# Cross attention in float32: context in natural token order, one placing transfer a batch, loads spread over the groups

**Profile.** How to read it: one execution, slowest core, us unless ns; L and a number is a source line. 1 busy time by engine, 2 the same in 40 slices (tenths; PEclk the granted TensorE clock), 3 DMA queues, 4 the chain that set the end, 5 groups by cost and what they waited for, 6 DMA issues and landing times.

```text
span 248.2 us, 5011 instructions; the slowest of 8 cores (239.5 to 248.2 us)
## 1 busy us (share of the span) xinstructions
PE 231.4 (93%) x1670; PEld 174.1 (70%) x1670; DVE 144.1 (58%) x327; ACT 159.9 (64%) x759; POOL 100.2 (40%) x148
## 2 busy tenths in 40 slices
PE   6799999997989999299999999999999999996994
PEld 2699988786666766168668668668668668664763
DVE  0675812645875873458568777647647647657115
ACT  2567856998797881758698678568558558647000
POOL 5006025966553352043474464255255255255100
PEclk9999999999999999869999999999999999999999
DMA  5999940098377465944667555546546636647315
GB/s 139 293 306 320 320 149 4 3 226 218 62 194 221 139 159 170 271 81 101 189 195 213 173 168 144 149 133 169 142 119 171 158 105 173 157 127 210 80 51 211
DMA packets 23147, 41.04 MB, mean 165 GB/s; under 512 B 2961, under 2 KB 9387, under 8 KB 23122
## 3 DMA queue, kind: packets, MB, share of 16 engines
q1 hardware_dynamic: 18770, 27.93, 41.8%
q0 software_dynamic: 3632, 11.80, 16.1%
q10 hardware_dynamic: 720, 1.00, 1.4%
HBM read 18.96 MB, written 5.24 MB: 97 GB/s over the span
## 4 chain that ended last, share of the span: by engine, by line
PE 62%; DMA 12%; DVE 8%; ACT 6%; SPq 4%; POOL 4%; issue 2%; ACTq 0%; DVEq 0%
PE bank L717 24%; PE bank L671 18%; PE bank L704 6%; PE bank L687 6%; PE bank L608 5%; ACT probs L453 5%; DMA ctx_raw<-ctx 4%; PE bank L641 3%; DMA x_raw<-x 3%; DMA wo_raw<-wo 3%; POOL probs L355 3%; SPq L291 2%; DVE turned L548 2%; DMA probs_t<-turned 2%; SPq L283 2%
## 5 line engine op out<-in xcount | busy, mean ns | idle before, releaser
L453 ACT ACTIVATE probs<-bank,neg_max 128x77 f32<-128x77 f32 x320 | 100.1, 361 | 17.8 <-DVE neg_max L534 17.8
L355 POOL TENSOR_TENSOR probs<-probs,rsum 128x308 f32<-128x308 f32 x80 | 59.3, 742 | 100.6 <-DVE rsum L540 100.0
L717 PE MATMUL bank<-o_t,wo_split 128*128 128x512 f32 x300 | 74.8, 404 | 5.8 <-DVE wo_split L524 5.1
L453 ACT ACTIVATION_READ_ACCUMULATOR probs<-bank,neg_max 128x1 f32 x320 | 77.2, 241 | 0.0
L671 PE MATMUL bank<-x_split,wq_split 128*128 128x512 f32 x300 | 74.9, 402 | 0.0
L717 PEld LDWEIGHTS bank<-o_t,wo_split 128*128 128x128 f32 x300 | 57.7, 195 | 21.2 <-DVE o_t L554 6.9
L671 PEld LDWEIGHTS bank<-x_split,wq_split 128*128 128x128 f32 x300 | 55.0, 188 | 14.9 <-issue 1.7
L548 DVE STREAM_TRANSPOSE turned<-probs 128x384 f32<-128x384 f32 x80 | 45.4, 569 | 28.7 <-POOL probs L355 28.3
L534 DVE TENSOR_REDUCE neg_max<-bank 128x4 f32<-128x308 f32 x80 | 32.6, 469 | 25.2 <-PE bank L687 25.1
L469 ACT ACTIVATE o_t<-bank 128x512 fp32r<-128x512 f32 x20 | 12.2, 609 | 36.7 <-PE bank L704 36.7
L687 PEld LDWEIGHTS bank<-keys,queries 32*128 32x128 f32 x640 | 19.7, 186 | 13.7 <-issue 13.7
(11 more groups left out here) (32 smaller groups left out, 121.3 us busy)
## 6 DMA issues: line engine op xcount, KB each, us to landing
probs_t<-turned SPq DMA_DIRECT2D x80, 192.0 KB, 3.5
x_raw<-x POOLq DMA_DIRECT2D x15, 256.0 KB, 4.0
tile_out<-x POOLq DMA_DIRECT2D x15, 256.0 KB, 3.2
out<-tile_out POOLq DMA_DIRECT2D x15, 256.0 KB, 2.4
weights_raw<-wk SPq DMA_DIRECT2D x8, 320.0 KB, 9.0
weights_raw<-wq SPq DMA_DIRECT2D x5, 320.0 KB, 9.6
wo_raw<-wo SPq DMA_DIRECT2D x5, 320.0 KB, 7.1
x_raw<-x SPq DMA_DIRECT2D x5, 256.0 KB, 9.4
```

What stands on the lines that cost most here:

```text
L355: nc.gpsimd.tensor_tensor(tiles_of(h), tiles_of(h), rsum[:, n % 2, h, :].unsqueeze(2).to_broadcast([P, QT, N_TXT]), ALU.mult).then_inc(pro ...
L453: last = nc.scalar.activation(tiles_of(h)[:, t, :], bank(h)[:, t * N_TXT:(t + 1) * N_TXT], ACT.Exp, bias=neg_max[:, n % 2, h, t:t + 1], ac ...
L717: last = nc.tensor.matmul(bank_at, wo_s[:, w, c, k * P:(k + 1) * P], o_t[b % 2][:, c, o, :], start=c == 0 and i == 0, stop=c == CC - 1 and ...
```

**Old kernel.**

| what | before |
|---|---|
| median of 3 runs | 248.32 us (247.78 to 249.07) |
| profiled execution, its own time | 250.04 us |
| span of its slowest core (core 5) | 248.2 us |
| spans of cores 0 to 7 | 246.3, 240.8, 240.6, 245.4, 239.5, 248.2, 240.5, 245.6 us |
| granted clock of cores 0 to 7 | 0.984, 0.999, 1.000, 0.986, 1.000, 0.986, 1.000, 0.986 |
| core 5, 95 to 110 us | granted clock 0.78, TensorE busy 9.94 of 15.00 us |
| TensorE busy, core 5 | 231.4 us (93%) |
| VectorE, ScalarE, GpSimd busy | 144.1, 159.9, 100.2 us |
| key projections on TensorE (L608) | busy 17.7 us, idle before 2.2, of it 1.7 for ScalarE |
| waits of TensorE for moved probabilities | 1.4 us, once |
| wait of ScalarE for wo itself | 2.2 us, once |

**Task.**

```python
B, S, C, CA, HEADS, HD, N_TXT = 32, 512, 640, 1024, 20, 32, 77
q = heads(x @ to_q_w)                        # x: 32 x 512 x 640
k, v = heads(ctx @ to_k_w), heads(ctx @ to_v_w)   # ctx: 32 x 77 x 1024
p = softmax(q @ k.T / sqrt(HD))              # per head, 512 x 77
out = merge(p @ v) @ to_out_w + to_out_b + x
```

**Modification.** The context keeps its own token order. Each batch gets 78 columns in the split context (the last is zero), the values of every third token form a tile of 104 rows (26 of each batch), and one transfer a batch puts them into token order. The turned probabilities use the same order, so 26 rows are moved instead of 32. The zeroing of values goes, and the zeroing of the pad columns comes. Two loads of wo go ahead of the placing transfers, the others between the moves of later groups. The second batch's x is loaded by the sync queue instead of GpSimd. ScalarE's split of wo no longer waits for placed values; VectorE's does, and does its share for chunks 0 and 1 a group earlier. Residuals are loaded one a group. Key chunks 0 to 2 go pass by pass.

```diff
+TR = -(-N_TXT // KB)
+NP = KB * TR
+TILE = B * TR
+TOKP = B * NP
+KEYS_BY_PASS = 3
...
-X_LOAD = {0: [(1, 0), (1, 1), (1, 2)], 1: [(1, 3), (1, 4)]}
-X_LOAD.update({first + i: ...})
+X_LOAD = {first + i: ...}
 X_SPLIT = {p + 1: chunks for p, chunks in X_LOAD.items()}
+X_SPLIT.update({1: [(1, 0), (1, 1), (1, 2)], 2: [(1, 3), (1, 4)]})
...
+            return ctx_s[:, a, k, :].rearrange("p (b n) -> p b n", n=NP)[:, :, 0:N_TXT]
...
-            return probs[:, h, :, :].rearrange("p t (k q) -> p t k q", q=SQ)
+            return probs[:, h, :, :].rearrange("p t (q k) -> p t k q", k=KB)
...
 def place_values(b, columns, moved):
-    for k in range(KB):
-        rows = REST if k == KB - 1 else SQ
-        sp.dma_start(values[k:k + KB * (rows - 1) + 1:KB, b, columns],
-                     v_tokens[b * rows:(b + 1) * rows, k, columns]).then_inc(moved, DMA)
+    sp.dma_start(values[:, b, columns], v_tokens[b * TR:(b + 1) * TR, :, columns]).then_inc(moved, DMA)
...
-  turned[n % 2][i * SQ:(i + 1) * SQ, :, :, :, :].rearrange("p k h t q -> p k (h t q)"))\
+  turned[n % 2][i * SQ:i * SQ + TR, :, :, :, :].rearrange("p k h t q -> p k (h t q)"))\
...
+                for c in range(CC):
+                    sp.wait_ge(x_low, c + 1)
+                    load_x(sp, 1, c)
                 move_probs(0)
-                sp.wait_ge(values_clear, 1)
...
                 for n in range(1, ROUND_A + 1):
                     move_probs(n)
+                sp.wait_ge(v_done, 2 * KB)
+                load_wo(0)
+                load_wo(1)
                 sp.wait_ge(v_copied, 2 * KB)
                 place_values(0, V_COLUMNS[1], first_values_b)
-                place_values(1, slice(0, C), values_moved)
-                load_wo(0)
-                move_probs(ROUND_A + 1)
-                for b in range(2, B):
+                for b in range(1, B):
                     place_values(b, slice(0, C), values_moved)
-                for k in range(1, CC - 1):
-                    load_wo(k)
-                move_probs(ROUND_A + 2)
-                load_wo(CC - 1)
-                for n in range(ROUND_A + 3, GROUPS):
+                for n in range(ROUND_A + 1, ROUND_A + CC - 1):
+                    move_probs(n)
+                    load_wo(n - ROUND_A + 1)
+                for n in range(ROUND_A + CC - 1, GROUPS):
                     move_probs(n)
...
+ nc.gpsimd.memset(ctx_s[:, :, :, :].bitcast(F32).rearrange("p a k (b n) -> p (a k) b n", n=NP)
+                  [:, :, :, N_TXT:NP], 0.0).then_inc(ctx_pads_clear, 1)
- nc.gpsimd.memset(values[:, :, :], 0.0).then_inc(values_clear, 1)
...
                     if p == O_BEHIND - 1:
                         pool.wait_ge(v_done, 2 * KB)
-                        for u in range(OUT_SLOTS - 1):
-                            load_residual(u)
+                    if O_BEHIND - 1 <= p < O_BEHIND + OUT_SLOTS - 2:
+                        load_residual(p - O_BEHIND + 1)
...
 # ScalarE, weight_high
-                    elif n == WO:
-                        act.wait_ge(first_values_b, KB * DMA)
-                        act.wait_ge(values_moved, (B - 1) * KB * DMA)
 # VectorE, weight_low
+                    if n == WO:
+                        dve.wait_ge(first_values_b, DMA)
+                        dve.wait_ge(values_moved, (B - 1) * DMA)
...
-                    for n in WO_SPLIT.get(p - 1, ()):
+                    for n in WO_SPLIT.get(p - 1, ()) if p > O_BEHIND else ():
                         weight_low(n)
...
                     turn_probs(p, 3)
+                    for n in WO_SPLIT.get(p, ()) if p < O_BEHIND else ():
+                        weight_low(n)
...
-                    if k == 0:
-                        pe.wait_ge(w_high, 1)
+                    if k < KEYS_BY_PASS:
+                        pe.wait_ge(w_high, k + 1)
...
-   ctx_s[:, a, k, tile_columns(tile)], v_split_chunk(v, w)[:, 0, :],
+   ctx_s[:, a, k, tile::KB], v_split_chunk(v, w)[:, 0, :],
```

More of the change, by code:

```diff
@@ L44 @@
 PASSES = ((0, 0), (1, 0), (0, 1))
-REST = N_TXT - (KB - 1) * SQ
-TILE = B * SQ
-TILE_TOKENS = (TILE, TILE, B * REST)
+TR = -(-N_TXT // KB)
+NP = KB * TR
+TILE = B * TR
+TOKP = B * NP
 ROUND_A = 3
@@ L110 @@
 X_PARTS = ((0, 1), (2, 3), (4,))
-X_LOAD = {0: [(1, 0), (1, 1), (1, 2)], 1: [(1, 3), (1, 4)]}
-X_LOAD.update({first + i: [(b, c) for c in X_PARTS[i]] for b, first in ((2, 2), (3, 7)) for i in range(len(X_PARTS))})
+X_LOAD = {first + i: [(b, c) for c in X_PARTS[i]] for b, first in ((2, 2), (3, 7)) for i in range(len(X_PARTS))}
 X_SPLIT = {p + 1: chunks for p, chunks in X_LOAD.items()}
+X_SPLIT.update({1: [(1, 0), (1, 1), (1, 2)], 2: [(1, 3), (1, 4)]})
 def cross_attention(nc, x, ctx, wq, wk, wv, wo, bias, out):
@@ L129, in cross_attention @@
         rsum = sbuf("rsum", [P, 2, HG, QT])
-        values = sbuf("values", [ROWS, B, C])
+        values = sbuf("values", [NP, B, C])
+        sbuf("same_phase", [P, 16])
         x_raw = sbuf("x_raw", [P, CC, S])
@@ L141, in cross_attention @@
             raw = sbuf("weights_raw", [P, RAW_SLOTS, C], scope=early)
-        probs_t = [sbuf(f"probs_t{i}", [ROWS, I, HG, QT * SQ]) for i in range(2)]
+        probs_t = [sbuf(f"probs_t{i}", [NP, I, HG, QT * SQ]) for i in range(2)]
         with ExitStack() as early:
@@ L146, in cross_attention @@
         with ExitStack() as early:
+            sbuf("before_v_tokens", [P, CC, C], scope=early)
             v_tokens = sbuf("v_tokens", [P, KB, C], scope=early)
@@ L154, in cross_attention @@
         with ExitStack() as early:
-            ctx_s = sbuf("ctx_split", [P, 2, KC, TOK], F32R, scope=early)
+            ctx_s = sbuf("ctx_split", [P, 2, KC, TOKP], F32R, scope=early)
         with ExitStack() as early:
@@ L175, in cross_attention @@
         v_used, v_done, v_copied = sem("v_used"), sem("v_done"), sem("v_copied")
-        values_clear, values_moved = sem("values_clear"), sem("values_moved")
+        ctx_pads_clear, values_moved = sem("ctx_pads_clear"), sem("values_moved")
         first_values_a, first_values_b = sem("first_values_a"), sem("first_values_b")
@@ L219, in load_x, with context, raw_context @@
             eng.dma_start(x_raw[:, c, :], x[b, c * P:(c + 1) * P, :])\
-               .then_inc(x_loaded[c] if b > 0 else first_x_loaded[c], DMA)
-        def tile_columns(k):
-            return slice(k * TILE, k * TILE + TILE_TOKENS[k])
+               .then_inc(x_loaded[c] if b >= 2 else first_x_loaded[c], DMA)
+        def context(a, k):
+            return ctx_s[:, a, k, :].rearrange("p (b n) -> p b n", n=NP)[:, :, 0:N_TXT]
+        def raw_context(k):
+            return ctx_raw[:, k, :].rearrange("p (b n) -> p b n", n=N_TXT)
         def tiles_of(h):
@@ L357, in normalise @@
                                             ALU.mult).then_inc(probs_ready, 1)
+                nc.gpsimd.memset(ctx_s[:, :, :, :].bitcast(F32).rearrange("p a k (b n) -> p (a k) b n", n=NP)
+                                 [:, :, :, N_TXT:NP], 0.0)\
+                    .then_inc(ctx_pads_clear, 1)
                 nc.gpsimd.memset(probs[:, :, :, N_TXT:ROWS], 0.0).then_inc(pads_clear, 1)
-                nc.gpsimd.memset(values[:, :, :], 0.0).then_inc(values_clear, 1)
                 pool.dma_start(bias_t[:, :], bias).then_inc(bias_loaded, DMA)
@@ L387, in context_high @@
                     act.wait_ge(ctx_loaded[k], DMA)
-                    nc.scalar.activation(ctx_s[:, 0, k, :], ctx_raw[:, k, :], ACT.Copy).then_inc(ctx_high, 1)
+                    nc.scalar.activation(context(0, k), raw_context(k), ACT.Copy).then_inc(ctx_high, 1)
                 def weight_high(n):
@@ L414, in copy_keys @@
                     act.wait_ge(k_done, m + 1)
[L415 to L421, removed]
+                    nc.scalar.activation(keys[:, m, :].rearrange("p (b n) -> p b n", n=N_TXT),
+                                         bank(m)[:, 0:TOKP].rearrange("p (b n) -> p b n", n=NP)[:, :, 0:N_TXT],
                                          ACT.Copy, scale=SCALE).then_inc(k_copied, 1)
@@ L427, in copy_v @@
                     act.wait_ge(v_done, m + 1)
-                    nc.scalar.activation(v_tokens[0:TILE_TOKENS[k], k, columns],
-                                         bank(V_BANK[k])[0:TILE_TOKENS[k], 0:columns.stop - columns.start],
+                    nc.scalar.activation(v_tokens[0:TILE, k, columns],
+                                         bank(V_BANK[k])[0:TILE, 0:columns.stop - columns.start],
                                          ACT.Copy).then_inc(v_copied, 1)
                 def x_high_part(b, c):
-                    if b > 0:
-                        act.wait_ge(x_loaded[c], DMA * b)
+                    if b >= 2:
+                        act.wait_ge(x_loaded[c], DMA * (b - 1))
                     else:
-                        act.wait_ge(first_x_loaded[c], DMA)
+                        act.wait_ge(first_x_loaded[c], DMA * (b + 1))
                     if b > 1:
@@ L518, in context_low @@
                     dve.wait_ge(ctx_high, k + 1)
```

(33 more changed lines are left out.)

**Outcome.** The edit saved 2.6% of the run time.

The changed kernel takes 241.87 us in the median of four executions and 241.33 us in that of the three compared (241.21 to 242.41 us), the kernel before 248.05 us beside it; the ratio of the executions compared is 0.9737, 95% interval 0.9685 to 0.979, or 6.5 us. The profiled execution of the changed kernel took 241.33 us itself, with a slowest core of 239.5 us; the one of before had taken 250.04 us with 248.2 us.

The account below looks back on a forecast made before the run. TensorE was taken to bound the kernel, all but unbroken from 12.7 us on. The sum was 248.3 - 5.1 - 2.9 - 1.4 - 0.3 = 238.6 us, range 235.8 to 241.8 us.

Parts of the forecast that it names:

- the main gap: TensorE's largest gap, before the first output projection: 5.06 us lost, forecast to go entirely.
- The main cause: Sync queue chain before the first output projection, placing transfers then wo: gap 5.06 us plus clock loss 2.9 us, 8.0 us.
- The reason I gave: Before the first output projection: 5 placing transfers for 15, wo loaded earlier, ScalarE not waiting; wo split well before 99 us.
- another wait of the same queue: TensorE's wait for moved probabilities: only once, 1.4 us in the tail, so smaller transfers would save little.
- The second chain: Two TensorE gaps before the first value sums, 2.4 us together, of which 1.4 us were counted as gain.
- Its cause: Before the first value sums: ScalarE held 1.9 us by the second batch's x, which the sync queue would load earlier.
- The term left out: Value projections' weights from every third column: strongest way to slower, 10.1 us back, time 248.7 us; slower had chance 0.02.
- The 70 ns that I feared: Possible addition to each of 144 value projection products, mean 182 ns, from weights in every third column: 10.1 us.
- The base: Starting time of the sum, 248.3 us, from which the counted losses were subtracted.
- The 240 us: End of cores without the clock's fall, near 240 us, read as agreeing with the 8.0 us gain.
- The start: Key chunks' pass order at the start: at most 0.5 us of idle time waiting for VectorE; 0.3 us in the sum.

**Why the prediction was right, and where its steps failed.**

I predicted 238.6 us (235.8 to 241.8 us) against 248.32 us; the time is 241.87 us (241.33 us in the executions compared) against 248.05 us beside it, at the upper end of the range. The direction and the main gap were right, the size was not: 9.7 us were forecast and the ratio of 0.9737 makes 6.5 us.

**The main cause, right.** I said the gap of 5.06 us before the first output projection and the 2.9 us that the clock lost behind it would go. They did: on core 5 the projection starts without a gap and takes 3.56 us in place of 6.46 us. The main cause of the measured gain is this chain through the sync queue: placing transfers, then wo, then its split. With the token order alone, the time was 245.62 us with 5 placing transfers and 249.11 us with 15 of the same bytes, on one chip where the kernel before took 251.56 us: the number of transfers alone makes 3.5 us of the 5.9 us. With 15, ScalarE waited 4.7 us for placed values and TensorE 4.4 us for the split wo on core 5; with 5, ScalarE waited 1.6 us and TensorE not at all.

**The reason I gave, only half right.** I took the fewer transfers and the earlier wo as one remedy. They are two, and each is enough for that gap. The changed kernel with the wo loads put back behind the transfers has no gap (the six cores at full or nearly full clock end at 236.9 to 240.9 us); the kernel before with the earlier wo alone has none either, and takes 244.50 us (ratio 0.9808). What both add shows at another wait of the same queue, which I had put at little: TensorE's waits for moved probabilities come to as much as 1.8 us on a core with the loads put back and 2.8 us with the earlier wo alone, and to 0.4 us at most with both (up to 2.6 us before).

**The second chain, undervalued.** I counted 1.4 us for the two gaps of TensorE before the first value sums (the products of probabilities and values). They shrank by 1.5 us on core 5, but only 0.7 us of that is time won, since TensorE comes to the first of them later, behind longer value projections. What I missed is that cores 3 and 7 of the kernel before, at 245.4 and 245.6 us, lost their clock behind that gap: 1.93 us idle on core 3, then a granted clock of 0.77 from 60 to 75 us. Curing the large gap alone therefore left core 7 at 245.5 us. The new token order keeps the small gap at 0.3 us.

**Its cause, half right.** I said that ScalarE was held by the second batch's x, and that the sync queue's earlier load would free it. The wait was real, though I read it too large: of the 1.9 us on core 5, only 1.2 us fell before this gap; the rest lies before 36 us and belongs to the first batch. On each of the eight cores of the kernel before, ScalarE waited 0.7 to 1.4 us there, and the gap was 0.4 to 0.5 us longer than that wait. In the changed kernel the wait is gone on all cores. But the loader is not why: with x by GpSimd again, all else as changed, the wait is gone too, the gap is 0.3 us and the time 239.71 and 241.18 us. GpSimd's transfers of x landed in 3.8 to 4.8 us there and in 5.8 to 6.4 us before. The smaller moves of probabilities are about half of this: with 32 rows moved again, on another chip, they took 4.8 to 5.6 us, and two cores waited 0.5 us for x. The other half is not settled; it is not the number of placing transfers. Of the small gap that is left without any wait for x, the longer value projections hide a part: with those short again it is 0.58 us in place of 0.27 us.

**The term left out.** The weight loads from every third column were only my way to a slower time, and the sum had nothing for them. They cost 2.0 us of TensorE (24.46 us of value projections for 22.46 us). With the same 104 columns adjacent, a weight load falls from 225 to 168 ns and 27 products from 4.01 to 3.33 us; cores then end about 1 us earlier, the rest turns into waits. The products over 384 columns hide the load (6.64 for 6.56 us), those over 256 do not: I took a mean over 384 columns and did not look at the shorter ones. The 70 ns that I feared came close for a load (57 ns more), but a product grew by 14 ns in the mean.
**The base, wrong.** I took the losses of an execution of 250.04 us off a median of 248.32 us. The two profiled executions differ by 8.7 us (250.04 to 241.33 us), all executions compared by 6.5 us: the profiled core had lost more than the median execution did. The 240 us that I read off the cores without the fall was no floor either: the four cores that had kept their clock went from 239.5 to 240.8 us down to 237.0 to 238.3 us.

**The start, read from one core.** I counted a gain of 0.3 us, from the 0.4 to 0.5 us that core 5 waited for VectorE between key chunks. On the other seven cores of the kernel before that wait was 1.1 to 2.0 us, and in the changed kernel it is 0.7 us at most; on six of them the value projections start 0.8 to 1.8 us earlier, so there I counted too little. On core 5 they start 1.3 us later: a first gap of 1.90 us was followed by a granted clock of 0.72 from 6 to 12 us, and its key products lasted 19.12 us, against 18.03 us on core 4, without such a gap. That core is the slowest, at 239.5 us where the others end at 237.0 to 238.9 us, and the slowest core gives the time. That a fall of the clock met core 5 at the start may be chance of this execution; one trace does not show it. Against that, the steady groups and the tail gave 1.6 us that I had not counted.

**What to carry to other kernels.**

When a chain of transfers holds the bottleneck engine, count its issues as well as its bytes: 15 placing issues merged into 5 took the wait for wo off, and so did another order; doing both took off a further wait of the same queue. Read the losses of every core, not of the slowest alone: a cure of one core's gap shows the next core's, a small gap on the slowest core can be a large one on the others, and the sum must start from the time of the execution that the losses were read from. A gap that closes is time won only if the work behind it starts earlier. A layout that saves transfers can charge another engine for the stride, so look at the shortest operation that must hide the load.

**What the runs showed of the hardware.**

- The clock's answer to a gap is not the same each time. In the kernel before, 1.93 us idle on core 3 were followed by a granted clock of 0.77 (60 to 75 us), 1.81 us on core 4 by none (its mean is 1.000). On core 0, 5.57 us of idle were followed by 0.51 from 102 to 109 us, about the lower level of 1.2 GHz.
- The chips differ: the kernel before took 248.05 us on one, 251.56 and 250.83 us on two others. On the one of 251.56 us, a kernel with the token order alone ran core 1 at 0.81 from 18 to 26 us although TensorE was busy without a break from 12 us on, so times are compared only with those of kernels run beside them.
